# Mixture-of-experts tile loop: expert up projection with the weights as the stationary operand, weights fetched per tile

**Profile.** One profiled execution on the slowest core, in us unless ns is written; L12 is line 12 of the kernel. 1 busy time (PEld: TensorE's weight loads), 2 busy tenths in 40 slices (PEclk: granted clock), 3 DMA queues, 4 the chain that ended last, 5 costly groups with the idle time before them and its releaser, 6 DMA issues.

```text
span 284.8 us, 5474 instructions
## 1 busy us (share of the span) xinstructions
PE 232.5 (82%) x1146; PEld 157.0 (55%) x1147; DVE 187.3 (66%) x578; ACT 126.3 (44%) x321; POOL 118.7 (42%) x185
## 2 busy tenths in 40 slices
PE   7697999876966965846999999999999999999200
PEld 4331435563763644713557777777777777776100
DVE  1653677889798896464585777677766767767053
ACT  2243566663463654405212455555455544555100
POOL 4090204346647548425500144444444444444430
PEclk9777799978679777596899999999999999999755
DMA  6899700001100001992312011121111111110093
GB/s 187 230 404 357 205 3 0 1 10 31 39 9 28 28 9 37 382 363 107 94 56 50 20 50 47 47 55 47 43 44 54 50 47 50 42 50 11 0 326 117
DMA packets 20208, 26.56 MB, mean 93 GB/s; under 512 B 4367, under 2 KB 14612, under 8 KB 19938
## 3 DMA queue, kind: packets, MB, share of 16 engines
q1 hardware_dynamic: 17794, 22.16, 24.3%
q0 software_dynamic: 2400, 4.24, 4.6%
HBM read 20.24 MB, written 6.86 MB: 95 GB/s over the span
## 4 chain that ended last, share of the span: by engine, by line
PE 66%; DVE 12%; DMA 7%; issue 6%; ACT 4%; POOL 2%; SPq 1%; POOLq 0%; DVEq 0%; ACTq 0%
PE bank L1132 11%; PE bank L1134 10%; PE bank L1141 10%; PE bank L979 7%; PE bank L1151 5%; PE bank L955 3%; PE bank L985 3%; PE bank L1108 3%; DMA slots<-payload,slot_i 2%; PE bank L937 2%; PE bank L1007 2%; DMA wv_sb<-in_L_xattn_W_v 2%; DVE topf L723 2%; PE bank L902 2%; PE bank L1015 2%
## 5 line engine op out<-in xcount | busy, mean ns | idle before, releaser
L428 POOL DMA_INDIRECT chosen<-yt,meta x43 | 42.2, 981 | 65.0 <-DMA chosen<-yt,meta 42.7
L410 POOL DMA_INDIRECT slots<-payload,slot_i x32 | 31.5, 983 | 29.6 <-ACT payload L565 20.8
L593 ACT ACTIVATE hidT<-bank 128x384 f32<-128x384 f32 x43 | 21.1, 491 | 50.3 <-PE bank L1151 50.3
L1141 PEld LDWEIGHTS bank<-we_sb,hidT 128*128 128x128 f32 x258 | 35.4, 191 | 12.7 <-issue 1.8
L883 DVE TENSOR_TENSOR work<-work 128x384 f32<-128x384 f32 x43 | 24.0, 558 | 22.2 <-ACT work L596 22.1
L1141 PE MATMUL bank<-we_sb,hidT 128*128 x258 | 35.9, 275 | 1.3 <-ACT hidT L593 1.3
L1132 PE MATMUL bank<-we_sb,tokT 128*128 x86 | 36.3, 504 | 0.0
L1134 PE MATMUL bank<-we_sb,tokT 128*128 x86 | 34.8, 486 | 0.0
L868 DVE TENSOR_TENSOR work<-bank,room 128x384 f32<-128x384 f32 x43 | 24.0, 558 | 8.7 <-issue 7.5
L388 POOL TENSOR_TENSOR pr<-ex,srec 128x512 f32<-128x512 f32 x16 | 16.6, 1044 | 29.2 <-DVE srec L686 29.0
L979 PE MATMUL bank<-room,prT 128*128 (+1 forms) x128 | 25.8, 368 | 2.2 <-ACT prT L513 1.9
(11 more groups left out here) (170 smaller groups left out, 410.3 us busy)
## 6 DMA issues: line engine op xcount, KB each, us to landing
we_sb<-in_L_ffn_We SPq DMA_DIRECT2D x1, 4608.0 KB, 16.2
room<-in_L_ffn_be SPq DMA_DIRECT2D x1, 3072.0 KB, 10.8
tok<-slots SPq DMA_DIRECT2D x43, 65.0 KB, 1.8
room<-chosen SPq DMA_DIRECT2D x8, 256.0 KB, 4.5
room<-in_L_ffn_be SPq DMA_DIRECT2D x1, 1536.0 KB, 9.1
room<-in_x SPq DMA_DIRECT2D x1, 1024.0 KB, 7.7
out_dram<-room SPq DMA_DIRECT2D x8, 128.0 KB, 2.1
slots<-pad_row SPq DMA_DIRECT2D x13, 65.0 KB, 1.9
```

The source lines that it names most:

```text
L410: g.indirect_dma_start(out=slots[:, :], out_offset=bass.IndirectOffsetOnAxis(ap=slot_i[:, par, j, k:k + 1], axis=0), in_=payload[:, par, j ...
L428: g.indirect_dma_start(out=chosen[:, :], out_offset=bass.IndirectOffsetOnAxis(ap=meta[:, v, 1:2].bitcast(U32), axis=0), in_=yt[:, v, :], i ...
L1141: ins = t.matmul(bank[4][:, 0:D], hidT[:, par, c * P:(c + 1) * P], w[:, c, :], start=(c == 0), stop=(c == RC - 1))
```

**Timings so far.**

| what | before |
|---|---|
| median time | 282.92 us |
| profiled execution: time / span | 286.51 us / 284.8 us |
| PE, DVE, ACT, POOL busy over the span | 232.5, 187.3, 126.3, 118.7 us |
| 160 to 200 us (tile loop): PE, DVE, ACT busy, granted PE clock | 39.52, 28.37, 21.75 us, 1.00 |
| 160 to 200 us: DMA share, GB/s | 0.17, 44 |
| the two up matmuls, L1132 and L1134: count, mean of one | 86 each, 504 and 486 ns |
| down matmuls, L1141: count, mean of one | 258, 275 ns |
| copy of the transposed hidden tile, ACT L593 | 43 times 491 ns |
| scaling of the result, ACT L602 | 43 times 392 ns |

**Task.**

```python
# x: 8 x 256 x 128, 12 experts, two per token, D = 128, HR = 384
x = x + tanh(g_xattn) * cross_attention(layernorm(x), ctx, mask)
xf = layernorm(x).reshape(-1, D)                  # 2048 tokens
ys = geglu(xf @ Ws1 + bs1) @ Ws2 + bs2            # shared expert
top_val, top_idx = top_k((xf @ Wr + br) / 1.5, 2); w = softmax(top_val)
h   = einsum("nd,edh->enh", xf, We1) + be1        # We1: 12 x 128 x 768
act = a * gelu(g)          where a, g = split(h)  # 384 wide each
yE  = einsum("enh,ehd->end", act, We2) + be2      # only the two chosen count
x = x + tanh(g_ffn) * (ys + weighted sum of the two chosen yE)
```

**Patch.** The up projection takes 128 columns of the expert's weights as the stationary operand and the token tile as the moving one, three pieces for each half. Hidden values come out with the hidden index on partitions, which is what the down projection takes, so the hidden transposes and their copy go. Biases become one value per partition: `be1` is loaded as 12 rows, transposed once on TensorE, and each tile's six columns are copied into `b1_now`; the gelu takes its bias from there, and one VectorE instruction per piece adds the other bias and multiplies. `We1` is no longer kept on chip: SyncE loads each tile's expert weights into one of four buffers. The down projection follows one step after the up projection instead of two, and PE's order in a step becomes up of i, down of i-1, token transpose of i+1.

```diff
-            sp.dma_start(we1_sb[:, :, :], We1.rearrange("e d n -> d e n")).then_inc(S["ld_we"], 16)
+            sp.dma_start(b1_raw[:, :], be1).then_inc(S["ld_b1"], 16)
...
-            sp.dma_start(b1_flat[:, 0:early * HE], every_b1[0:early * HE].partition_broadcast(P)).then_inc(S["ld_b1"], 16)
-            sp.wait_ge(S["pv_pe"], NT)
-            sp.dma_start(b1_flat[:, early * HE:E * HE], every_b1[early * HE:E * HE].partition_broadcast(P)
-                         ).then_inc(S["ld_b2"], 16)
-            sp.dma_start(room[:, E * HE:E * (HE + D)], every_b2.partition_broadcast(P)).then_inc(S["ld_b2"], 16)
+            sp.dma_start(room[:, 0:E * D], be2.rearrange("e n -> (e n)").partition_broadcast(P)).then_inc(S["ld_b2"], 16)
...
             def load(k, u):
+                since(sp, k, 4, S["a_pe"], k - 3)
...
+                e = nc.values_load(exp_i[0:1, bass.ds(k, 1)], engines=(mybir.EngineType.SP,), min_val=0,
+                                   max_val=E - 1, skip_runtime_bounds_check_because="a count, cut at E - 1")
+                sp.dma_start(w_now[:, u, :], We1[bass.ds(e, 1), :, :].rearrange("e d n -> (e d) n")
+                             ).then_inc(weights_in[u], 16)
...
  ScalarE, a step (after the copy of tokT of tile i+1):
-                if on(i, 1, TILES):
-                    act.wait_ge(S["hidT_pe"], i)
-                    since(act, i, 3, S["y_pe"], i - 2)
-                    a.activation(hidT[:, 1 - par, :], bank[6][:, 0:HR], ACT.Copy).then_inc(S["hidT_done"], 1)
                 if on(i, 0, TILES):
-                    act.wait_ge(S["gb_done"], i + 1)
-                    a.activation(gel[:, par, 0:HR], gel[:, par, 0:HR], ACT.Gelu).then_inc(S["gelu_done"], 1)
+                    act.wait_ge(S["g_pe"], i + 1)
+                    act.wait_ge(S["b1_done"], i + 1)
+                    since(act, i, 2, S["hid_done"], RC * (i - 1))
+                    for c in range(RC):
+                        a.activation(gel[:, par, c * P:(c + 1) * P], bank[par][:, c * P:(c + 1) * P], ACT.Gelu,
+                                     bias=b1_now[:, par, RC + c:RC + c + 1]).then_inc(S["gelu_done"], 1)
...
  VectorE, a step (three 384-wide operations go; the add of b2 of tile i-2 stays behind these):
+                if on(i, 1, TILES):
+                    dve.wait_ge(S["a_pe"], i)
+                    since(dve, i, 3, S["y_pe"], i - 2)
+                    for c in range(RC):
+                        dve.wait_ge(S["gelu_done"], RC * (i - 1) + (c + 1))
+                        v.scalar_tensor_tensor(out=hid[:, 1 - par, c * P:(c + 1) * P], in0=bank[3 - par][:, c * P:(c + 1) * P],
+                                               scalar=b1_now[:, 1 - par, c:c + 1], in1=gel[:, 1 - par, c * P:(c + 1) * P],
+                                               op0=ALU.add, op1=ALU.mult).then_inc(S["hid_done"], 1)
...
+                if on(i, -1, TILES):
+                    copy_biases(i + 1, 1 - par)
...
  TensorE, a step:
                 if on(i, 0, TILES):
+                    pe.wait_ge(weights_in[u], (i - u) * 4 + 16)
                     pe.wait_ge(S["tokT_done"], i + 1)
+                    for out, lo, signal in ((bank[par], HR, "g_pe"), (bank[2 + par], 0, "a_pe")):
+                        for c in range(RC):
+                            ins = t.matmul(out[:, c * P:(c + 1) * P], w_now[:, u, lo + c * P:lo + (c + 1) * P],
+                                           tokT[:, par, :], start=True, stop=True)
+                        ins.then_inc(S[signal], 1)
                 if on(i, 1, TILES):
+                    w = pick(we2_sb, expert_of(i - 1))
+                    since(pe, i, 2, S["yb_done"], i - 1)
...
+                    for c in range(RC):
+                        pe.wait_ge(S["hid_done"], RC * (i - 1) + (c + 1))
+                        ins = t.matmul(bank[4][:, 0:D], hid[:, 1 - par, c * P:(c + 1) * P], w[:, c, :], start=(c == 0),
+                                       stop=(c == RC - 1))
+                    ins.then_inc(S["y_pe"], 1)
+                if on(i, -1, TILES):
+                    turn_tokens(i + 1, (u + 1) % 4)
```

More of the change, by code:

```diff
@@ L73, in flamingo_block @@
         room = sb("room", [P, sum(sizes)])
-        b1_all = room[:, 0:E * HE].rearrange("p (e n) -> p e n", e=E)
-        b2_all = room[:, E * HE:E * (HE + D)].rearrange("p (e n) -> p e n", e=E)
+        b2_all = room[:, 0:E * D].rearrange("p (e n) -> p e n", e=E)
         x_sb = room[:, 0:sizes[0]].rearrange("p (b j d) -> p b j d", b=B + 2, j=J)
@@ L94, in flamingo_block @@
         ws2_sb = sb("ws2_sb", [P, SC, D])
-        we1_sb = sb("we1_sb", [P, E, HE])
+        w_now = sb("w_now", [P, 4, HE])
+        b1_sb = sb("b1_sb", [P, E, 2 * RC])
+        b1_now = sb("b1_now", [P, 2, 2 * RC])
+        b1_raw = sb("b1_raw", [E, HE])
         we2_sb = sb("we2_sb", [P, E, RC, D])
@@ L185, in flamingo_block @@
         tokT = sb("tokT", [P, 2, P])
-        hidT = sb("hidT", [P, 2, HR])
         work = sb("work", [P, 2 * (HE + D)])
@@ L209, in flamingo_block @@
         up_pe gel_done hidS_done yS_pe yS_done
-        tokT_pe tokT_done meta_done g_pe a_pe gb_done ab_done gelu_done hid_done hidT_pe hidT_done y_pe yb_done yt_done
+        b1T_pe b1T_done b1_done tokT_pe tokT_done meta_done g_pe a_pe gelu_done hid_done y_pe yb_done yt_done
         fin_a fin_pool stored""".split()
@@ L214, in flamingo_block @@
         tile_in = [sem(f"tile_loaded{i}") for i in range(4)]
+        weights_in = [sem(f"weights_loaded{i}") for i in range(4)]
         tile_out = [sem(f"results_scattered{i}") for i in range(4)]
@@ L290, in _ @@
             sp.dma_start(slots[E * CAP:E * CAP + P, :], pad_row[:, :]).then_inc(S["pads_stored"], 16)
[L291 to L294, removed]
             sp.wait_ge(S["scores_pe"], NT)
@@ L523, in step @@
             def step(s, par):
+                if isinstance(s, int) and s == B:
+                    act.wait_ge(S["b1T_pe"], 1)
+                    a.activation(b1_sb[:, :, :].rearrange("p e c -> p c e"),
+                                 bank[4][:, 0:2 * RC * E].rearrange("p (c e) -> p c e", e=E), ACT.Copy
+                                 ).then_inc(S["b1T_done"], 1)
                 if on(s, 2):
@@ L859, in _, with copy_biases @@
             dve.wait_ge(S["table_done"], 2)
-            dve.wait_ge(S["ld_b1"], 16)
-            dve.wait_ge(S["ld_b2"], 32)
+            dve.wait_ge(S["b1T_done"], 1)
+            dve.wait_ge(S["ld_b2"], 16)
+            def copy_biases(k, par):
+                since(dve, k, 2, S["hid_done"], RC * (k - 1))
+                v.tensor_copy(b1_now[:, par, :], pick(b1_sb, expert_of(k))).then_inc(S["b1_done"], 1)
             def tile(i, u):
                 par = u % 2
[L865 to L873, removed]
+                if on(i, 1, TILES):
[6 more added lines that the diff above has]
+                                               op0=ALU.add, op1=ALU.mult).then_inc(S["hid_done"], 1)
                 if on(i, 2, TILES):
@@ L879, in tile @@
                     v.tensor_tensor(yt[:, w, :], bank[4][:, 0:D], b2, ALU.add).then_inc(S["yb_done"], 1)
[L880 to L884, removed]
+                if on(i, -1, TILES):
+                    copy_biases(i + 1, 1 - par)
+            copy_biases(0, 0)
             tile_steps(dve, tile)
@@ L1029, in step @@
                     pe.wait_ge(S["fold_evac"], 6)
+                if isinstance(s, int) and s == B:
+                    pe.wait_ge(S["xnT_done"], B + 1)
+                    pe.wait_ge(S["ld_b1"], 16)
+                    for c in range(2 * RC):
+                        ins = t.transpose(bank[4][:, c * E:(c + 1) * E], b1_raw[:, c * P:(c + 1) * P], ident[0:E, 0:E])
+                    ins.then_inc(S["b1T_pe"], 1)
                 if on(s, 1):
@@ L1097, in _ @@
             pe.wait_ge(S["x2T_kept"], B)
+            pe.wait_ge(S["b1T_done"], 1)
             for c in range(4):
@@ L1110, in _ @@
                 ins.then_inc(S["yS_pe"], 1)
-            pe.wait_ge(S["ld_we"], 32)
+            pe.wait_ge(S["ld_we"], 16)
             pe.wait_ge(S["table_done"], 2)
@@ L1125, in tile @@
                 if on(i, 0, TILES):
[L1126 to L1130, removed]
-                    pe.wait_ge(S["tokT_done"], i + 1)
[L1132 to L1143, removed]
+                    pe.wait_ge(weights_in[u], (i - u) * 4 + 16)
+                    pe.wait_ge(S["tokT_done"], i + 1)
+                    for out, lo, signal in ((bank[par], HR, "g_pe"), (bank[2 + par], 0, "a_pe")):
[3 more added lines that the diff above has]
+                        ins.then_inc(S[signal], 1)
                 if on(i, 1, TILES):
-                    pe.wait_ge(S["hid_done"], i)
+                    w = pick(we2_sb, expert_of(i - 1))
+                    since(pe, i, 2, S["yb_done"], i - 1)
                     if isinstance(i, int) and i == 1:
@@ L1150, in tile @@
                     for c in range(RC):
```

(5 more changed lines are left out.)

**Outcome.** The edit cost 9.2% of the run time.

The changed kernel took 313.81 us (median of four, 309.24 to 316.54) against 284.75 us for the kernel before, measured with it. The ratio of 1.0916, with a 95% interval from 1.0721 to 1.1111, leaves out disturbed executions, two of the changed kernel's four among them. The profiled execution of the changed kernel took 309.24 us over a span of 307.5 us. The profile of the kernel before belongs to an execution of 286.51 us, 3.6 us above its fastest, which matters where the attention stages are compared.

What follows compares the result with a forecast made beforehand. PE was taken to bound the tile loop at 2.54 us a tile. A 2.8 us tile adds 43 x 0.26 = 11 us, and 6 us come back: 282.9 + 11 - 6 = 288 us, range 280 to 297.

Steps and rivals of the forecast that it cites:

- The round trip: Tile loop: PE waits every tile for the token transpose and ScalarE's copy, adding about 0.6 us a tile.
- the loop's jump back: Tile loop: some of the cost of jumping back hides in PE's wait; no separate size given.
- The second chain: Tile loop: gelu behind the tokT copy, products, then the add of b2 freeing the bank; may add up to 0.2 us.
- VectorE costs nothing: Tile loop: VectorE's lighter work changes no time, because VectorE is off the path.
- Taking the hidden transposes away: Tile loop, PE: hidden transposes leave PE, saving 0.33 us a tile; the up projection keeps as many columns.
- What is given back: Outside the tile loop: scatter free of the up-bias broadcast, perhaps 4 us; shorter pipeline drains some 2 us sooner.
- The weight fetch and the clock: Tile loop: per-tile weight loads fit, DMA busy 17% there; opposite risk, a lower granted clock as PE pauses every tile.

**Why the prediction was wrong.**

**The main cause.** The changed kernel is slower because every tile of its loop runs through a chain over three engines (TensorE, ScalarE, VectorE), one link after the other: token transpose, its copy, three gelus, three products, the read of the expert number, the add of b2, down projection, next token transpose. It takes 3.35 us; TensorE's own work for a tile is 2.12 us. The chain is closed by one choice in the change, the token transpose at the end of TensorE's step. With that transpose back at the head of the step, and all else of the change kept, the kernel took 267.17 us and 2.27 us a tile, which is 5% faster than the kernel before.

**The round trip: right.** The prediction said that TensorE would wait in every tile for a transpose and ScalarE's copy, and put the tile at 2.8 us. With the rest of the chain cut, by moving either the add of b2 or the gelus forward, the tile measured 2.79 and 2.80 us, and the kernel 289.65 and 288.73 us. In the changed kernel the up projection starts 0.64 us after its token transpose. The price of the round trip alone is 2.79 - 2.27 = 0.52 us a tile on average, and 2.75 - 2.12 = 0.63 us in tiles that nothing interrupts; the forecast was 0.6. Its parts missed in opposite directions: TensorE waits 0.37 us where 0.45 was forecast, but the up projection, starting from a wait, holds TensorE for 1.44 us instead of the 1.34 that it takes when it follows other work, which was not forecast. That the loop's jump back would partly hide in the wait came too: in the kernel before, three tiles of four took 2.4 us and the fourth 2.9, with the add moved they took 2.75 and 2.83.

**The second chain: the step that failed.** The prediction named it (gelu behind the copy, then the products, then the add of b2 that frees the down projection's bank), called it about as long as TensorE's own path, and let it add up to 0.2 us, of which its 2.8 us held almost nothing; it also said that VectorE costs nothing, being off the path. That chain adds 3.35 - 2.79 = 0.56 us a tile, or about 23 us over 42 steps: nearly all of what the loop missed, which was forecast 11 us longer and became 35.6 us longer. Its links were never priced one by one. From the start of the token transpose, the copy begins after 0.31 us, the gelus after another 0.18, the first product 0.39 behind the first gelu; the three products take 0.87 us, and the add starts 0.28 us behind them, because VectorE's sequencer begins to read the expert number only when it has started the last product; add and handing over to TensorE take 0.53 us. That is 2.56 us, where the up projection would let the down projection start after 0.64 + 1.44 = 2.08 us. The down projection then starts from a wait as well and holds TensorE for 0.79 us instead of 0.67. Together that is the 0.60 us between 3.35 and 2.75 us in tiles that nothing interrupts.

Two of those links are longer than the wide instructions in their place before: three gelus of 128 columns take 0.88 us in a row, where one of 384 columns took 0.51 us, and the three products take 0.87 us, where the single multiplication behind the gelu took 0.56 us (though each now takes in a bias, for which the kernel before had two adds of 0.56 and 0.55 us). The Trainium skill, "ScalarE: Activation LUTs", section "Rules for kernel authors", budgets about 0.3 us for each activation and 0.83 ns for each element. For 128 elements that is an estimate of 0.41 us; the trace agrees roughly, with a mean of 369 ns. The Trainium skill, "Perfetto Trace Analysis", section "Optimizing Scalar/DVE Operations", says that splitting instructions may let work finish sooner where such an engine is not saturated but leaves gaps on others. The pieces did overlap here (the first product starts 0.39 us behind the first gelu); whether the split paid is open, since no run tried undivided instructions.

**Taking the hidden transposes away: right, but hidden.** TensorE's work per tile did fall; it shows only once the chain is broken, as 2.12 us between token transposes where the kernel before, undisturbed, took 2.40 us (170.54 to 172.94 us).

**What is given back: right in kind, its size not settled.** The prediction put 4 us on scatters no longer slowed by the broadcast of the up biases, and 2 us on the shorter end. The slowest scatter of attention landed in 3.1 us instead of 6.9, and the end is 2.4 us shorter. The changed kernel's profile reaches the first copy of `tokT` 10.5 us sooner than the profile of the kernel before; the four kernels that differ from it only in the tile loop reach it 5.8 to 8.4 us sooner, all against an execution 3.6 us above the fastest of the kernel before. How much of that belongs to the missing 4608 KB load of weights at the start, to the scatters, and to the higher granted clock in the first 40 us (0.96 against 0.83) was not tried.

**The weight fetch and the clock: right.** With the fetch left out after four tiles the tile stays at 3.33 us, against 3.35. The lower clock that the prediction feared did not come: PE was busy for 31.3 of 40 us and the granted clock stayed at 1.00, the 2.4 GHz level.

**What to carry to other kernels.**

When the order of an engine's steps changes, start at one semaphore and walk round the loop until the same instruction of the next tile, adding every instruction that stands ahead in each engine's own list, not only those that the data needs; the loop cannot turn faster than that sum. Leave independent work on TensorE between a transpose and the matmul that needs its copy. A chain through in-order engines can be cut at more than one link: here moving one transpose, one add or three gelus each gave 0.55 us a tile or more, and the first gave 1.08 us, because it opened the round trip too.

**What was not expected of the hardware.**

Reading an expert number takes VectorE's sequencer 0.30 us (median 303 ns of 86 reads), and in an ordered list it stands in the way of the next instruction: the add of b2 began 0.28 us behind the products although its data had long been there. In the first steps, which are written out ahead of the loop, the read began earlier, beside the second product; the add began 0.02 us behind the products and a tile took 3.07 us. Fetching 384 KB for each tile at 155 GB/s cost the tiles of the loop nothing that the run without it shows (3.33 against 3.35 us). With the transpose put back the fetch ran at 224 GB/s and a DMA share of 0.77; token loads landed in 2.5 us instead of 1.8 (medians), and the chain that ended last goes in part through one that took 3.57 us. So the fetch may no longer be free at that pace; no run took it away there.
